# Expert tiles of the first twenty sequences run in turns beside the last attention slots

### Which function is being tuned?

```python
Q = (layernorm(x) @ Wq.T + bq)  # K, V from ctx; 16 heads of width 8
attn = softmax(Q @ K.T * 8 ** -0.5)
x = x + (attn @ V) @ Wo.T + bo

h0 = layernorm(x)
e = argmax(h0 @ Wr + br)        # one of 8 experts for each token
h = gelu(h0 @ W1[e] + b1[e])    # 128 -> 512
h = gelu(h @ W2[e] + b2[e])     # 512 -> 256
x = x + h @ W3[e] + b3[e]       # 256 -> 128
```

### Which lines change?

The counts after five quads (20 sequences, `QA = 5`) give a first set of tables. Among 20 sequences' rows at least 13 tiles (`NA`) are full for any split, and these run first, the first nine of them (`TAIL`) in turns with what the attention has left after slot 31. The other 26 tiles (`NZ`) follow from the final counts, less what was taken. The idle matmuls behind the attention go. Layer 1 has two PSUM banks in place of four. The scatters of the late slots stand in other slots, and inside a slot projection and quotients, and ScalarE's copies and the last exponentials, change places.

```diff
+QA = 5
+NA = 4 * QA - NE + 1
+NZ = NT - NA
+TAIL = LAST - NB + 1
...
-        ps1, ps2, psY, psX = ps[0:4], ps[4:6], ps[6], ps[7]
+        ps1, ps2, psY, psX = ps[0:2], ps[2:4], ps[6], ps[5]
...
-            sp.wait_ge(S["scattered"], 16 * NB)
+            sp.wait_ge(S["scattered"], 16 * 4 * QA)
+            sp.wait_ge(S["v_ps"], PAIRS)
             def tile(m, c):
+                if isinstance(m, int) and c == NA:
+                    sp.wait_ge(S["tables"], 3)
+                    sp.wait_ge(S["scattered_late"], 16 * (NB - 4 * QA))
...
+            def late_heads_t(n, t):
+                W(pe, "on_ready", n + 1)
+                W(pe, "x2_ready", NB - 4)
+                W(pe, "g_sb", t)
+                nc.tensor.transpose(psX[:, P:2 * P], On[:, n % 2, :], ident).then_inc(S["e_ps"], 1)
...
-            for i in range(FIRST, LAST + 1):
+            for i in range(FIRST, NB):
...
-                if seq(i - 4):
-                    project(i - 4)
                 if seq(i - 2):
                     out_t(i - 2)
+                if seq(i - 4):
+                    project(i - 4)
...
-                if i > NB:
-                    W(pe, "exp_done", 4 * NB)
-                    spin(3)
-            pe.wait_ge(S["rk_in"], QUADS)
-            spin(60)
-            pe.wait_ge(S["pos_ready"], QUADS)
...
-                if c >= 2:
-                    pe.wait_ge(S["h1_ready"], 4 * (t - 1))
+                if c >= 1:
+                    pe.wait_ge(S["h1_ready"], 4 * t)
+                else:
+                    W(pe, "exp_done", 4 * (NB - 1) + 2)
...
             def turn(m, c):
+                i = NB + c if c < TAIL else None
                 layer1(m, c)
+                if i is not None:
+                    if seq(i - 2):
+                        out_t(i - 2)
+                    if seq(i - 4):
+                        project(i - 4)
+                    if seq(i - 1):
+                        weighted(i - 1)
                 if c >= 2:
                     layer3(m, c - 2)
+                if i is not None and seq(i - 3) and c >= 1:
+                    late_heads_t(i - 3, c + 1)
                 if c + 1 < NT:
                     load(m, c + 1)
+                if i is not None and pair_if(i, 7) is not None:
+                    normed2_t(pair_if(i, 7), i)
+                if i is not None and i % 2:
+                    small(i)
                 if c >= 1:
                     layer2(m, c - 1)
+            late_heads_t(NB - 3, 0)
             load(0, 0)
-            all_tiles(pe, turn, NU, NG6)
+            all_tiles(pe, turn, TAIL, NG6)
...
 # ScalarE: a slot, and a turn
+                early(i)
                 if seq(i):
                     exponentials(i, 2)
                     exponentials(i, 3)
-                early(i)
...
                 hidden1(m, c)
+                if i is not None and seq(i - 3) and c >= 1:
+                    late_heads_out(i - 3, c + 1)
                 if c + 1 < NT:
                     transposed(m, c + 1)
+                if i is not None:
+                    if seq(i - 1):
+                        sums_out(i - 1)
+                    early(i)
...
 # VectorE
+            for i in range(FIRST, NB - 1):
...
+                slot(i)
+                if i == NB - 4:
+                    first_counts()
+                if i == NB - 3:
+                    first_rows()
+            experts_of(0, NA)
+            first_taken()
...
+            def step(m, c):
+                if 1 <= c < NU:
+                    slot(NB + c - 2)
+                if c == NU:
+                    slot(NB + 1)
+                if NU <= c <= TAIL:
+                    slot(NB + c - 1)
+                if c == TAIL:
+                    last_counts()
+                turn(m, c)
+                if c == TAIL:
+                    last_rows()
+                if c == TAIL + 1:
+                    experts_of(NA, NZ)
+                    dve.wait_ge(S["tables"], 4)
+            all_tiles(dve, step, 2 * NG6, NU)
...
 # GpSimd
+            def scatters(i):
+                return {28: [15, 16], 29: [17, 18], 30: [19], 32: [20, 21, 22], 33: [23], 36: [24, 25], 37: [26, 27],
+                        40: [28, 29], 41: [30, 31]}.get(i, [i - 13] if 0 <= i - 13 < 15 else [])
...
             def turn(m, c):
+                if isinstance(m, int) and c <= TAIL:
+                    slot(NB + c)
+                if isinstance(m, int) and c == NA:
+                    W(pool, "tables", 4)
                 if c >= NU:
+                    if isinstance(m, int) and c - NU == NA:
+                        moved(pool, "stored", 0, NA - 1)
                     store(m, c - NU)
                 residual(m, c)
```

More of the change, by code:

```diff
@@ L37 @@
 FIRST, LAST = -5, 4 * (QUADS - 1) + 12
+QA = 5
+NA = 4 * QA - NE + 1
+NZ = NT - NA
+TAIL = LAST - NB + 1
 C_ID, C_LT, C_ONE, C_MASK, C_FIRST, C_REGION, C_TRI, C_JT = 0, P, 2 * P, 3 * P, 3 * P + 4, 3 * P + 12, 3 * P + 20, 3 * P + 84
-C_HALF = C_JT + NT
+C_HALF = C_JT + NZ
 C_ROUND = C_HALF + 4
 C_ROW = C_ROUND + NE
-C_JROW = C_ROW + NT
+C_ROWA = C_ROW + NZ
+C_JROW = C_ROWA + NA
 C_ALL = C_JROW + NJ
@@ L92, in build @@
         PadTile = sb("PadTile", [P, ROW])
+        skip = sb("skip", [P, NE])
+        cnti = sb("cnti", [P, NE], I32)
+        ntile = sb("ntile", [P, NE])
+        taken = sb("taken", [P, NE])
+        cumw = sb("cumw", [P, NE, NE])
+        cum = sb("cum", [P, NE])
+        past = sb("past", [P, NZ, NE])
+        pastn = sb("pastn", [P, NZ, NE])
+        texp = sb("texp", [P, NZ])
+        tdone = sb("tdone", [P, NZ])
+        wexp_i = sb("wexp_i", [P, NT], I32)
+        trow_i = sb("trow_i", [P, NT], I32)
@@ L94, in build @@
+        Vst = sb("Vst", [P, 2, 2, NH * VW])
+        NM = sb("NM", [P, 2, P])
+        Sh = sb("Sh", [P, 2, P])
+        Ex = sb("Ex", [P, 2, NH * P])
+        OTs = sb("OTs", [P, T])
+        On = sb("On", [P, 2, D])
+        OT = sb("OT", [P, 2, P])
+        x2T = sb("x2T", [P, T])
         with ExitStack() as att:
             ctxs = sb("ctxs", [P, TOKENS], where=att)
+            Km = sb("Km", [P, 2, NJ, T], where=att)
             xn = sb("xn", [P, 2, 2, D], where=att)
             xnT = sb("xnT", [P, T], where=att)
-            Kf = sb("Kf", [P, 3, T], where=att)
@@ L99, in build @@
             Qf = sb("Qf", [P, 2, T], where=att)
             Qr = sb("Qr", [P, 2, T], where=att)
-            Km = sb("Km", [P, 2, NJ, T], where=att)
             Qm = sb("Qm", [P, 2, NJ, T], where=att)
-            Vst = sb("Vst", [P, 2, 2, NH * VW], where=att)
-            NM = sb("NM", [P, 2, P], where=att)
+            Kf = sb("Kf", [P, 3, T], where=att)
             RowOne = sb("RowOne", [P, NJ, P], where=att)
-            Sh = sb("Sh", [P, 2, P], where=att)
-            Ex = sb("Ex", [P, 2, NH * P], where=att)
@@ L108, in build @@
[L108 to L111, removed]
-        with ExitStack() as ffn:
[L114 to L124, removed]
+        with ExitStack() as ffn:
@@ L125, in build @@
             G = sb("G", [P, 2 * NU, ROW], where=ffn)
+            W2s = sb("W2s", [P, NU, 4 * D2], where=ffn)
+            Ws = sb("Ws", [P, NU, WA], where=ffn)
             GT = sb("GT", [P, NU, P], where=ffn)
-            Ws = sb("Ws", [P, NU, WA], where=ffn)
-            W2s = sb("W2s", [P, NU, 4 * D2], where=ffn)
             H1 = sb("H1", [P, NU, 4, P], where=ffn)
@@ L141, in build @@
                 s_ps max_done shT_ps shT_sb st_ps exp_done pv_ps ot_sb d_ps on_ready e_ps oT_sb f_ps x2_ready
-                ln2_stats ln2_rstd x2n_ready x2T_ps x2T_sb lg_ps lg_in onehot_ready rk_ps rk_in pos_ready scattered
+                ln2_stats ln2_rstd x2n_ready x2T_ps x2T_sb lg_ps lg_in onehot_ready rk_ps rk_in pos_ready scattered scattered_late
                 c_ln c_ln2 c_rec c_lg c_at c_tab c_pow c_pow2 base_ready
@@ L271, in tile @@
                 sp.dma_start(G[:, c % NG6, :], scratch[bass.ds(r, P), :]).then_inc(S[f"g_in{c % NG6}"], 16)
-            all_tiles(sp, tile, NG6 + NU, 0)
+            all_tiles(sp, tile, 2 * NG6 + NU, 0)
             for c in range(NT - NG6, NT):
@@ L315, in out_t @@
                     W(pe, "on_ready", n)
+                if n == NB - 1:
+                    W(pe, "x2_ready", n - 2)
                 for b in range(2):
@@ L325, in project @@
                     W(pe, "x2_ready", n)
-                mm(psS[1][:, 0:D], OT[:, n % 2, :], WoT[:], start=True, stop=True).then_inc(S["f_ps"], 1)
+                if n < NB - 4:
+                    home = psS[1][:, 0:D]
+                else:
+                    W(pe, "on_ready", min(n + 2, NB))
+                    home = psS[0][:, T:T + D]
+                mm(home, OT[:, n % 2, :], WoT[:], start=True, stop=True).then_inc(S["f_ps"], 1)
             def scores(n):
@@ L350, in weighted @@
                 W(pe, "exp_done", 4 * (n + 1))
-                W(pe, "oT_sb", n - 1)
+                if n < NB - 1:
+                    W(pe, "oT_sb", n - 1)
+                else:
+                    W(pe, "ot_sb", n)
```

(139 more changed lines are left out.)

### Where does the old version spend its time?

One profiled execution on the slowest core, in us unless ns is written; L12 is line 12 of the kernel. 1 busy time (PEld: TensorE's weight loads), 2 busy tenths in 40 slices (PEclk: granted clock), 3 DMA queues, 4 the chain that ended last, 5 costly groups with the idle time before them and its releaser, 6 DMA issues.

```text
span 362.9 us, 11591 instructions
## 1 busy us (share of the span) xinstructions
PE 338.0 (93%) x3795; PEld 289.2 (80%) x3795; DVE 196.1 (54%) x633; ACT 207.1 (57%) x597; POOL 211.0 (58%) x359
## 2 busy tenths in 40 slices
PE   8769999999999999999997798999999999999980
PEld 8655667777677777777776798999999999999980
DVE  2155667867777877867765471233444334443320
ACT  1235776676786676687564201666666666666640
POOL 4875455776679888898644861144444444444431
PEclk9967999999999999999999899999999999999996
DMA  5999900000000000000011123021222211222100
GB/s 139 291 394 418 291 10 4 2 2 3 6 27 32 17 31 32 16 32 31 31 34 46 58 103 88 9 65 41 61 65 65 61 53 55 65 65 58 42 15 0
DMA packets 19161, 25.91 MB, mean 71 GB/s; under 512 B 3234, under 2 KB 14372, under 8 KB 19120
## 3 DMA queue, kind: packets, MB, share of 16 engines
q1 hardware_dynamic: 16336, 19.05, 16.9%
q0 software_dynamic: 2784, 6.32, 5.0%
HBM read 17.86 MB, written 7.95 MB: 71 GB/s over the span
## 4 chain that ended last, share of the span: by engine, by line
PE 86%; POOL 3%; issue 2%; DVE 2%; ACT 2%; SPq 2%; DMA 0%; POOLq 0%; ACTq 0%
PE bank L521 19%; PE bank L297 10%; PE bank L507 10%; PE bank L359 8%; PE bank L345 6%; PE bank L440 5%; PE bank L530 5%; PE bank L304 4%; PE bank L326 3%; PE bank L397 3%; PE bank L425 2%; PE bank L404 2%; PE bank L317 2%; PE bank L398 2%; DVE NM L682 1%
## 5 line engine op out<-in xcount | busy, mean ns | idle before, releaser
L682 DVE TENSOR_REDUCE NM<-bank 128x4 f32<-128x512 f32 x128 | 84.5, 674 | 26.8 <-PE bank L345 26.7
L560 ACT ACTIVATE Ex<-bank 128x512 f32<-128x512 f32 x128 | 70.6, 613 | 33.8 <-PE bank L304 33.8
L1012 POOL DMA_INDIRECT out<-OUT,G x39 | 38.7, 992 | 75.6 <-DVE OUT L887 73.9
L521 PE MATMUL bank<-H,W2s 128*128 128x128 f32 x624 | 76.0, 275 | 0.0
L521 PEld LDWEIGHTS bank<-H,W2s 128*128 128x128 f32 x624 | 72.8, 192 | 0.0
L871 DVE COPY Ws<-WAll 128x774 f32 x39 | 22.0, 564 | 79.4 <-PE bank L530 78.3
L648 ACT ACTIVATE H<-bank,Ws 128x128 f32<-128x128 f32 x78 | 28.7, 367 | 44.0 <-PE bank L521 44.0
L639 ACT ACTIVATE H<-bank,Ws 128x128 f32<-128x128 f32 x156 | 44.5, 368 | 4.9 <-PE bank L507 2.4
L507 PE MATMUL bank<-GT,Ws 128*128 128x128 f32 x312 | 41.4, 276 | 1.2 <-ACT GT L630 1.2
L297 PE MATMUL bank<-Qm,Kf 32*128 32x512 f32 x256 | 39.4, 669 | 0.9 <-DVE NM L682 0.9
L507 PEld LDWEIGHTS bank<-GT,Ws 128*128 128x128 f32 x312 | 38.0, 192 | 1.7 <-ACT GT L630 1.7
(11 more groups left out here) (104 smaller groups left out, 522.3 us busy)
## 6 DMA issues: line engine op xcount, KB each, us to landing
G<-scratch SPq DMA_DIRECT2D x39, 128.5 KB, 2.1
W2All<-in_w SPq DMA_DIRECT2D x8, 512.0 KB, 10.2
WAll<-in_wa SPq DMA_DIRECT2D x8, 387.0 KB, 9.5
Rows<-in_x SPq DMA_DIRECT2D x7, 256.0 KB, 6.1
ctxs<-in_ctxT SPq DMA_DIRECT2D x7, 256.0 KB, 6.4
scratch<-PadTile SPq DMA_DIRECT2D x9, 128.5 KB, 11.4
out<-OUT,G POOLq DMA_INDIRECT x39, 2.4
B<-in_b SPq DMA_DIRECT2D x1, 512.0 KB, 14.2
```

The costliest lines, as they stand in the source:

```text
L521: ins = mm(ps2[h][:, 0:P], W2s[:, u, f * D2 + h * P:f * D2 + (h + 1) * P], H1[:, u, f, :], start=(f == 0), stop=(f == 3))
L560: A(Ex[:, n % 2, t * 512:(t + 1) * 512], psT[t][:, :], ACT.Exp, scale=SCALE).then_inc(S["exp_done"], 1)
L682: V.tensor_reduce(NM[:, n % 2, 32 * t:32 * t + NJ], (psT[0], psT[1], psS[0], psS[1])[t][:, :].rearrange("p (a b) -> p a b", b=P), axis=AX. ...
L1012: G_.indirect_dma_start(out=out, out_offset=bass.IndirectOffsetOnAxis(ap=G[:, c % NG6, 2 * D:ROW].bitcast(I32), axis=0), in_=OUT[:, c % NU ...
```

### What were the times without the change?

| what | before |
|---|---|
| median of 3 runs | 364.66 us (362.23 to 365.10) |
| profiled execution, its own time | 364.73 us |
| its span | 362.9 us |
| mean granted TensorE clock | 0.972 |
| TensorE busy | 338.0 us, 93% |
| VectorE, ScalarE, GpSimd busy | 196.1, 207.1, 211.0 us |
| TensorE on the chain that ended last | 86% |

### Did it help?

Faster: a run takes 6.8% less time than it did.

| what | before | after |
|---|---|---|
| median | 363.82 us (362.23 to 365.10) | 338.24 us (337.35 to 341.65) |
| ratio | | 0.9319, 95% interval 0.9265 to 0.9373 |
| span of the profiled execution | 362.9 us | 336.5 us |
| TensorE busy | 338.0 us | 314.1 us |

The account below looks back on a forecast made before the run. TensorE was taken to bound attention and experts, with a serial drain between; expert work 29.4 us earlier, less 8.5 us attention work and 4.5 us waits, gave about 16 us net: 349 us, range 342 to 358.

Parts of the forecast that it names:

- The reordering within the attention slots I take as neutral.: Attention slots: the changed order of work inside them was expected to bring no gain and no loss.
- the forecast's own sum: Whole kernel: 29.4 us earlier expert start, less 8.5 us attention work and 4.5 us waits, net about 16 us.
- drain of the last slot: Before the first expert tile: the last attention slot still needs about 4 to 5 us of small matmuls and copies.
- The forecast start of the expert part: Hand-over from attention to experts: first expert matmul near 195.5 us in place of 224.86 us, 29.4 us earlier.
- The cost of the mixed turns: Turns mixing expert tiles and attention: about 8.5 us of attention work plus 4 to 5 us waiting on in-order lists.
- the number of tiles and the 3.24 us of each: Expert part: tiles stay 39, keeping roughly 39 x 3.24 us and only beginning earlier.
- two banks for layer 1 in place of four do not stall: Expert layer 1: single-buffered banks should not stall, four gelus of 0.37 us ending well inside a 3.24 us turn.
- The strongest way to the other side: Nine mixed turns: held-up stores and weight copies add 3.5 us each, nothing gained, about 366 us; slower by over 1% 0.06.

Follow-up runs that it names:

- ScalarE's order alone: The kernel before with ScalarE's copies of a slot ahead of the last two exponentials, nothing else changed: 360.35 us against 364.28 us, ratio 0.9893.
- the swaps of TensorE and VectorE alone: The kernel before with head transposes ahead of the projection on TensorE and quotients ahead of the residual on VectorE: 360.38 us against 364.28 us.

### Why was the prediction wrong?

The main cause of the measured gain is what the prediction named: expert tiles fill the stretch in which TensorE had only idle matmuls to do. Between the last score matmuls and the first expert matmul lay 34.3 us before and 4.1 us after. With every change of order inside the slots but no tile beside the attention the kernel took 356.8 us, with the whole change 338.2 us, so this part, the tiles and what lets them run there, is worth about 18 us. The idle matmuls themselves were not the cause: with the 60 rounds of them ahead of the first tile left out, and still no tile beside the attention, the first expert matmul came only 0.8 us sooner behind the last head transposes, and the kernel took 357.7 us.

On interleaving, the Trainium skill, "Perfetto Trace Analysis", section "Optimization Strategy", says that where the most contended engine changes over time, interleaving these regimes may improve performance. This case's runs agree: TensorE bounds the attention and the experts, but in the drain between them, with the idle matmuls left out, it had nothing to do from 205 to 210 us while VectorE was busy for 3.77 us and GpSimd for 3.29 us; filling the drain with tiles brought the 18 us above.

**The step that failed: "The reordering within the attention slots I take as neutral."** It was not. In the profile of the changed kernel a slot takes 5.20 us in place of 5.41 us, and the last score matmuls end 5.5 us earlier. That is the largest part of the miss: the forecast's own sum was 29.4 - 8.5 - 4.5 = 16.4 us, the spans differ by 26.4 us, and of the 10 us between them 5.5 us come from the slots, 3.75 us from cheaper mixed turns and 0.8 us from a shorter drain of the last slot. The orders alone, in the kernel before, took it from 364.3 to 356.8 us, 7.5 us, of which about 6.4 us stand ahead of the end of the last score matmuls.

The term was put at nothing because TensorE is nearly always occupied in the attention. It was: 79.02 of 80 us busy. But a row that is busy need not be moving. In most odd slots the block of four score matmuls counted 0.99 us, in even slots 0.55 us, with waits between its matmuls that count as busy. One of them is the third matmul's wait for the bank that VectorE's quotients read: with the quotients earlier the block counted 0.89 us, and TensorE's stretch from the first small matmul to the weighted sums was 1.85 us in place of 2.00 us. And the weight loads of the query matmuls stood idle for 2.6 us in 80 us, 1.2 us more than with ScalarE's copy ahead of two exponentials that are needed only in the next slot.

ScalarE's order alone gave 360.35 us, the swaps of TensorE and VectorE alone 360.38 us, both together 356.78 us. These times add up, within their spread; the slots gain more together than apart, 0.21 us against 0.08 and 0.07 us. The traces say why: with the swaps alone those weight loads stood idle for 3.3 us, and with both orders for 1.4 us. The difference, 1.9 us in 15 slots, is 0.13 us a slot, which with the swaps' 0.07 us makes 0.20 us. The reverse agrees: with ScalarE's order alone undone in the changed kernel, a slot took 5.34 us in place of 5.20 us, the idle time was 3.3 us again, and the kernel took 342.4 us.

On busy time, the Trainium skill, "Perfetto Trace Analysis", section "Identifying the Most-Contended Engine", says that TensorE's matmul busy share is not a good measure of how close one is to the roofline. This case's traces agree: at 79.02 and 79.98 us busy in 80 us, in the kernel before and with all slot orders, it got 1124 and 1169 matmuls done.

**The forecast start of the expert part** was 195.5 us and it was 189.2 us. Of the 6.3 us, 5.5 us are those shorter slots; the drain of the last slot took 4.1 us where 4.9 us were allowed, which makes the other 0.8 us.

**The cost of the mixed turns** was put at 13 us, 8.5 us of attention matmuls and 4.5 us of waits. It was 9.25 us: counted from each matmul's start to the next one's, 5.0 us of attention matmuls and 4.4 us of stops (3.2 us of idle time), less 1.0 us for a stop that the kernel before had there too, and 0.9 us spread over many matmuls. The waits were sized about right, and for the reason given, the in-order lists; of the idle time 1.64 us were on ScalarE's copies for the router, 0.35 us on its copy of the gathered rows, 0.61 us on VectorE's weight copy, 0.60 us on gathers. The matmuls were put 3.5 us too high because their busy time came from a drain in which they stood alone. Five pairs of projection matmuls counted 2.3 us there, 0.46 us a pair; in a turn the next matmul starts 0.23 us after the pair does. And four of the five projections summed belong to the turns, not all.

**What held:** the number of tiles and the 3.24 us of each, to the hundredth; that two banks for layer 1 in place of four do not stall (75.00 us busy of 75.00 behind the mixed turns); that the stretch from the 39th tile's first matmul to the end does not change (16.5 us in both).

**The strongest way to the other side,** mixed turns of 3.5 us more each because GpSimd's scatters and VectorE's slots hold up the tiles, did not come. The late scatters waited 5.3 us for places, but the nine mixed turns cost about 1.0 us more each, and only two gathers were late, by 0.60 us in all, and one weight copy, by 0.61 us.

### What carries over to other kernels?

Where one stage drains through a serial chain and the next has work whose inputs are known early, split the tables that separate them and put the early share into the drain: the gain is the gap less what the drain's own work costs when it stands in dense turns, which is less than its busy time when it stood alone. Before a reordering is called neutral because the engine is busy, compare the same row in neighbouring slots, since a row that is longer in one of them may have a wait inside, as here 0.99 us against 0.55 us, and ask which result each in-order engine gives that another waits for. Where waits stand in a row, try their cures together: here one taken away alone was partly paid again at the next (2.6 us of idle weight loads became 3.3 us).

### What did the runs show of the hardware?

With the 60 rounds of idle matmuls left out, TensorE waited 12.3 us for the first gather, and from 205 us on its granted clock was 0.50, its lower level of 1.2 GHz. It stayed there until 220 us, and the first tile's layer 1 took 2.09 us, against 1.16 us with 60 rounds. So most of the idle matmuls earned their place: with 50 rounds the kernel took 354.92 us (354.05 to 355.91), with none 357.67 us (356.37 to 358.36). The kernel before, with all of them, still had a granted clock of 0.66 between 205 and 210 us, behind waits of 1.12 and 0.46 us, and twelve idle matmuls took 2.91 us there. With all slot orders the same twelve took 1.58 us at 1.00, behind waits of 1.17 and 0.46 us; why the clock fell in the one and not in the other stays open. On this the Trainium skill, "TensorE: Matmul & The Clock Gate", section "What's actually happening", says that the throttled state is the default, 1.2 GHz when idle, and that activity releases it; the 0.50 in the idle stretch agrees. In the changed kernel the tiles do this service: no idle matmul stands behind the attention, and the granted clock was 1.00 from 180 to 315 us.
